# Up weights of expert pairs 1 to 7 split into a rounded and a rest part, multiplied in three fp32r products

## The diff under test

The w1 and w3 weights of pairs 1 to 7 are loaded a second time, by a DMA on GpSimd's queue that casts fp32 to fp32r (`whigh`); VectorE subtracts that rounded part from the fp32 weights (`low`, into three buffers `wlow`). The transposed x is split likewise (`xh3`, `xl3`). The up step of these pairs is xh·whigh + xl·whigh + xh·wlow in fp32r. Pair 0 and the shared expert stay as they were. `gg_s` gets a place of its own, and the new tiles lie in room that the earlier stages leave.

```diff
--- before.py
+++ after.py
@@ -65,6 +65,9 @@
 SHARED = PAIRS
 STEPS = PAIRS + 1
 AHEAD = (2, 3)
+
+PARTED = (1, 2, 3, 4, 5, 6, 7)
+LBUF = 3
 
 LN_EPS, RMS_EPS = 1e-5, 1e-6
 SENTINEL, TAKEN = -1e30, -2e30
@@ -171,6 +174,12 @@
         rs3sq = place("rs3sq", 1)
 
 
+        gg_s = place("gg_s", SDB * P)
+        xh3 = place("xh3", D, F32R).rearrange("p (k t) -> p k t", k=KD)
+        xl3 = place("xl3", D, F32R).rearrange("p (k t) -> p k t", k=KD)
+        whigh = {c: place(f"whigh{c}", UCOLS, F32R) for c in PARTED[0:3]}
+
+
         wshared = place("wshared", SWCOLS)
         wpair = [place(f"wpair{i}", PCOLS[i]) for i in range(PAIRS)]
 
@@ -190,8 +199,9 @@
         gl_f = place("gl_f", HB * P, F32R).rearrange("p (j t) -> p j t", j=HB)
         pexp = [place(f"pexp{i}", 4 * P).rearrange("p (r s n) -> p r s n", r=2, s=2) for i in range(PBUF)]
         pvT = place("pvT", VT * P)
-        gg_s = place("gg_s", SDB * P)
-        assert plan["at"] <= end
+        for c in PARTED[3:5]:
+            whigh[c] = place(f"whigh{c}", UCOLS, F32R)
+        assert plan["at"] <= end, (plan["at"], end)
         plan["at"] = end
 
 
@@ -209,8 +219,10 @@
         gt = [place(f"gt_{i}", DB * P).rearrange("p (j t) -> p j t", j=DB) for i in range(2)]
         gg = place("gg", GG_PAIRS * C2)
         g_s = place("g_s", SDB * P).rearrange("p (j t) -> p j t", j=SDB)
-        assert plan["at"] <= at
-        plan["at"] = at
+        whigh[6] = place("whigh6", UCOLS, F32R)
+        whigh[7] = whigh[1]
+        wlow = [place(f"wlow{i}", UCOLS, F32R) for i in range(LBUF)]
+        plan["at"] = max(at, plan["at"])
 
         def up_at(w, k):
 
@@ -261,6 +273,8 @@
             sem("s_shared"), sem("s_out"))
         s_ffn = [[sem(f"s_ffn{i}{h}") for h in "ab"] for i in range(3)]
         s_pair = [sem(f"s_pair{i}") for i in range(PAIRS)]
+        s_high = {c: sem(f"s_high{c}") for c in PARTED}
+        low_done, xh3_done, xl3_done = sem("low_done"), sem("xh3_done"), sem("xl3_done")
 
         ones_set, consts_set, pads_set, tg_ready = sem("ones_set"), sem("consts_set"), sem("pads_set"), sem("tg_ready")
         var_ready, rstd_ready, stats_done, ssq_done = sem("var_ready"), sem("rstd_ready"), sem("stats_done"), sem("ssq_done")
@@ -380,7 +394,19 @@
             nc.gpsimd.memset(g[:, HID:HB * P], 0.0).then_inc(g_pad, 1)
             to_units(2)
             ternary(2)
+
+            def load_high(c):
+
+                nc.gpsimd.dma_start(whigh[c], pairs_in[c][:, 0:UCOLS]).then_inc(s_high[c], 16)
+
+            for c in PARTED[0:3]:
+                load_high(c)
+            pool.wait_ge(down_done, 1)
+            for c in PARTED[3:6]:
+                load_high(c)
             rsqrt(3, 3)
+            pool.wait_ge(mup_done, 4)
+            load_high(7)
 
         @block.scalar
         def _(act):
@@ -461,6 +487,10 @@
             nc.scalar.preload_act_table_set("silu_and_others")
             act.wait_ge(xcT_done, 3)
             nc.scalar.copy(xr3[:, 0, :], ps[:, LN3_BANKS[0], 0:P]).then_inc(xr3_done, 1)
+            act.wait_ge(xcT_done, 4)
+            act.wait_ge(xr3_done, KD)
+            for k in range(KD):
+                nc.scalar.copy(xh3[:, k, :], ps[:, LN3_BANKS[k], 0:P]).then_inc(xh3_done, 1)
             act.wait_ge(rs3_ready, 1)
             act.wait_ge(gate_done, 1)
 
@@ -658,7 +688,20 @@
                 to = att[:, h0 * AD:(h0 + 4 * n) * AD].rearrange("p (r j d) -> p r j d", j=4, d=AD)
                 mark(nc.vector.tensor_tensor(to, ov[:, :, :, 0:AD], den.unsqueeze(3).broadcast_to([P, n, 4, AD]), ALU.mult))
 
+            def low(c, w):
+
+                dve.wait_ge(s_high[c], 16)
+                dve.wait_ge(s_pair[c], 16)
+                if w == 0 and c - LBUF in PARTED:
+                    dve.wait_ge(mup_done, 2 * (c - LBUF) + 2)
+                for k in range(KD):
+                    nc.vector.tensor_tensor(wlow[c % LBUF][:, up_at(w, k)], wpair[c][:, up_at(w, k)],
+                                            whigh[c][:, up_at(w, k)].bitcast(F32), ALU.subtract).then_inc(low_done, 1)
+
+            low(1, 0)
+            low(1, 1)
             turned(0)
+            low(2, 0)
             turned(1)
             divide(0)
             divide(1)
@@ -713,14 +756,23 @@
                 link(nc.vector.tensor_reduce(tsum, top[:, 0:TOPK], AX.X, ALU.add))
                 link(nc.vector.reciprocal(tsum, tsum))
                 nc.vector.tensor_scalar(prob, mask, tsum, None, ALU.mult).then_inc(prob_ready, 1)
+                low(2, 1)
 
 
             choose()
+            for k in range(KD):
+                dve.wait_ge(xh3_done, k + 1)
+                nc.vector.tensor_tensor(xl3[:, k, :], ps[:, LN3_BANKS[k], 0:P], xh3[:, k, :].bitcast(F32),
+                                        ALU.subtract).then_inc(xl3_done, 1)
             for c in range(STEPS):
                 if c:
                     first(c)
+                if c and c + 2 < SHARED:
+                    low(c + 2, 0)
                 if c < SHARED:
                     second(c)
+                if c and c + 2 < SHARED:
+                    low(c + 2, 1)
             dve.wait_ge(mdown_done, STEPS)
             nc.vector.scalar_tensor_tensor(x4, moe_acc, tgate[:, 3:4], x3, ALU.mult, ALU.add).then_inc(o_ready, 1)
 
@@ -939,6 +991,12 @@
                 if c == SHARED:
                     pe.wait_ge(s_shared, 16)
                     terms = [[(xr3[:, k, :], wshared[:, (w * KD + k) * HE:(w * KD + k + 1) * HE]) for k in range(KD)] for w in range(2)]
+                elif c in PARTED:
+                    pe.wait_ge(s_high[c], 16)
+                    if c == PARTED[0]:
+                        pe.wait_ge(xl3_done, KD)
+                    terms = [[(xp[:, k, :], whigh[c][:, up_at(w, k)]) for k in range(KD) for xp in (xh3, xl3)]
+                             + [(xh3[:, k, :], wlow[c % LBUF][:, up_at(w, k)]) for k in range(KD)] for w in range(2)]
                 else:
                     pe.wait_ge(s_pair[c], 16)
                     terms = [[(xr3[:, k, :], wpair[c][:, up_at(w, k)]) for k in range(KD)] for w in range(2)]
@@ -946,6 +1004,8 @@
                     pe.wait_ge(pr_done, c - 1)
                 for w in range(2):
                     for n, (a, b) in enumerate(terms[w]):
+                        if c in PARTED and n == 2 * KD:
+                            pe.wait_ge(low_done, 2 * KD * (c - PARTED[0]) + KD * (w + 1))
                         last = nc.tensor.matmul(hbank(c, w)[:, 0:HE if c == SHARED else C2], a, b, start=n == 0,
                                                 stop=n == len(terms[w]) - 1)
                     last.then_inc(mup_done, 1)
```

## The computation

```python
x = x + tanh(g_ffn[1]) * _L1_ffn_ref(_layernorm(x), gate_w, gate_b, w1_shared, w2_shared, w3_shared, w1_routed, w2_routed, w3_routed)

def _L1_ffn_ref(...):
    logits = einsum('ed,btd->bte', gate_w, x)
    scores = sigmoid(logits) + gate_b
    weights, indices = top_k(scores, 4)
    weights = weights / weights.sum(-1, keepdims=True)
    shared_out = silu(x @ w1_shared) * (x @ w3_shared) @ w2_shared
    router_probs = (weights[..., None] * one_hot(indices, 16)).sum(-2)
    h1 = einsum('btd,edc->btec', x, w1_routed)
    h2 = einsum('btd,edc->btec', x, w3_routed)
    h3 = silu(h1 * h2)
    experts_out = einsum('btec,ecd->bted', h3, w2_routed)
    return shared_out + einsum('bted,bte->btd', experts_out, router_probs)
```

## Baseline

| what | value |
|---|---|
| time, median of 3 runs | 87.88 us (87.67 to 88.19) |
| the profiled execution's own time | 87.4 us |
| its span on the slowest core (core 6) | 85.6 us |
| spans of the eight cores | 83.0 to 85.6 us |
| TensorE (PE) busy | 77.5 us, 91% of the span |
| VectorE (DVE) busy | 36.5 us, 43% |
| ScalarE (ACT) busy | 33.9 us, 40% |
| GpSimd (POOL) busy | 10.8 us, 13% |
| DMA | 13.93 MB; 315 to 344 GB/s from 20 to 45 us, then almost nothing |
| mixture of experts, core 6 | from 49.4 us to the end |
| longest idle of TensorE on core 2 | 3.31 us, up to 10.30 us; on core 6 it is 1.16 us there |
| mean granted TensorE clock | core 6: 1.000; core 2: 0.955 |

### One profiled run, no edit

One profiled execution on the slowest core, in us unless ns is written; L12 is line 12 of the kernel. 1 busy time (PEld: TensorE's weight loads), 2 busy tenths in 40 slices (PEclk: granted clock), 3 DMA queues, 4 the chain that ended last, 5 costly groups with the idle time before them and its releaser, 6 DMA issues.

```text
span 85.6 us, 1500 instructions; the slowest of 8 cores (83.0 to 85.6 us)
## 1 busy us (share of the span) xinstructions
PE 77.5 (91%) x581; PEld 62.5 (73%) x581; DVE 36.5 (43%) x102; ACT 33.9 (40%) x76; POOL 10.8 (13%) x28
## 2 busy tenths in 40 slices
PE   5879499999999969995999999999999999999970
PEld 5768298588899969974657976676768676779850
DVE  0220769579725975440036865442224040423120
ACT  5020254600791492436686123336062442435300
POOL 7020600445334500000000200000000000000000
DMA  1979999999999999999971000000000000000001
GB/s 36 192 179 354 323 301 312 317 326 334 352 342 362 299 348 329 337 345 350 339 284 77 0 0 0 0 8 0 0 0 0 0 0 0 0 0 0 0 0 61
DMA packets 3318, 13.93 MB, mean 163 GB/s; under 512 B 496, under 2 KB 880, under 8 KB 2544
## 3 DMA queue, kind: packets, MB, share of 16 engines
q1 hardware_dynamic: 3312, 13.84, 50.1%
HBM read 13.71 MB, written 0.13 MB: 162 GB/s over the span
## 4 chain that ended last, share of the span: by engine, by line
PE 75%; DMA 8%; DVE 6%; ACT 4%; issue 2%; SPq 1%; POOL 1%
PE ps L949 24%; PE ps L975 12%; DMA lags<-in_lags 8%; PE ps L732 6%; PE ps L820 5%; PE ps L755 5%; PE ps L880 3%; PE ps L965 3%; PE ps L746 3%; PE ps L848 3%; PE ps L771 2%; ACT pexp L460 2%; PE ps L894 1%; PE ps L765 1%; PE ps L738 1%
## 5 line engine op out<-in xcount | busy, mean ns | idle before, releaser
L949 PE MATMUL ps<-wpair,xr 128*128 128x352 f32 x64 | 20.2, 461 | 0.0
L949 PEld LDWEIGHTS ps<-wpair,xr 128*128 128x128 f32 x64 | 11.6, 190 | 5.3
L732 PE MATMUL ps<-ones 128*128 128x128 f32 x78 | 12.8, 316 | 1.1 <-DVE ones L561 1.1
L732 PEld LDWEIGHTS ps<-ones 128*128 128x128 f32 x78 | 11.7, 228 | 1.3 <-DVE ones L561 1.1
L975 PE MATMUL ps<-wpair,gt 128*128 128x256 f32 x44 | 10.8, 379 | 0.0
L975 PEld LDWEIGHTS ps<-wpair,gt 128*128 128x128 f32 x44 | 8.2, 190 | 2.0
L689 DVE TENSOR_TENSOR pr<-ps,s 128x352 f32<-128x352 f32 x8 | 4.2, 524 | 10.5 <-PE ps L949 10.5
L482 ACT ACTIVATE sg<-pr,rs3sq 128x352 f32<-128x352 f32 x8 | 4.7, 590 | 8.1 <-DVE pr L689 8.1
L540 DVE TENSOR_TENSOR weighed_s<-ps,lags 128x1024 f32<-128x1024 f32 (+7 forms) x8 | 5.5, 751 | 4.3 <-POOL lags L367 3.4
L699 DVE TENSOR_TENSOR gg<-sg,prob 128x352 f32<-128x352 f32 x8 | 4.2, 526 | 7.1 <-ACT sg L482 6.9
L393 ACT ACTIVATE tern<-wf 128x682 fp32r<-128x682 f32 (+1 forms) x6 | 4.8, 801 | 4.3 <-DMA wf<-in_w 4.3
(11 more groups left out here) (150 smaller groups left out, 108.2 us busy)
## 6 DMA issues: line engine op xcount, KB each, us to landing
wpair<-in_pairs SPq DMA_DIRECT2D x6, 1088.0 KB, 24.0
wpair<-in_pairs SPq DMA_DIRECT2D x2, 960.0 KB, 18.9
wf<-in_w SPq DMA_DIRECT2D x4, 341.0 KB, 8.5
wf<-in_w SPq DMA_DIRECT2D x2, 384.0 KB, 11.3
ctxp<-in_wkv SPq DMA_DIRECT2D x1, 640.0 KB, 10.5
wshared<-in_shared SPq DMA_DIRECT2D x1, 608.0 KB, 29.9
lags<-in_lags SPq DMA_DIRECT2D x1, 576.0 KB, 6.8
kbd<-in_apart SPq DMA_DIRECT2D x1, 320.0 KB, 7.1
```

The source lines that it names most:

```text
L732: nc.tensor.matmul(ps[:, bank, 0:cols].rearrange("p (r n) -> p r n", n=P), ones, ones.unsqueeze(1).broadcast_to([P, cols // P, P]), start= ...
L949: last = nc.tensor.matmul(hbank(c, w)[:, 0:HE if c == SHARED else C2], a, b, start=n == 0, stop=n == len(terms[w]) - 1)
```

## A guess before measuring

TensorE was taken to bound the kernel where the change acts: 87.9 us - 2.9 (faster up steps) + 3.0 (idle before pair 1) = 88.0 us, with 0.5 us allowed for the slowest core. Expected 88.5 us, from 86.8 to 91.5.

## Measured

Run time went up by 8.5%.

| what | before | changed |
|---|---|---|
| time, median of 4 runs | 87.89 us | 95.64 us (94.81 to 96.37) |
| ratio, with its 95% interval | | 1.0848 (1.0741 to 1.0955) |
| the profiled execution's own time | 87.4 us | 96.37 us |
| its span, slowest core | 85.6 us | 94.6 us (core 1) |
| VectorE busy | 36.5 us | 48.2 us |

Ratios are formed from undisturbed runs alone, so they need not equal the quotient of two medians. The changed kernel is slower by 8.5%, where 88.5 us and at most 91.5 us had been forecast.

The account below looks back on a forecast made before the run.

Parts of the forecast that it names:

- The bound of the part that was changed: From 49.75 us to the end TensorE bounds the kernel; first two up steps 4.83 us, each later one 2.37 us.
- The gain of the three fp32r products: Up step of pairs 1 to 7: twelve fp32r products take 1.95 us instead of 2.37, saving 2.9 us over seven.
- The idle before pair 1: TensorE waits for the low part of x, which VectorE forms after the router's prob: 3.0 us added.
- a case in which a subtraction takes 0.35 us: VectorE's subtractions on SBUF operands are faster, the idle before pair 1 shrinks to 2.3 us, time 87.2 us.
- The sum of these two, 88.0 us: Whole kernel: 87.9 - 2.9 + 3.0 = 88.0 us, with 0.5 us allowed for the slowest of eight cores.
- The failed step: Loads and subtractions off the path: VectorE 3.1 us a pair against TensorE's 3.6; pair 1's part lands by about 39 us.
- That the loads would end near 60 us: Weight loads gain 5.0 MB; at 340 GB/s that is 15 us more, ending near 60 us.
- The danger that the forecast did name, the clock: Behind the new TensorE idle, 7 us at half clock would cost 3.4 us, giving 91.5 us; chance three in ten.
- a slow casting queue would stall VectorE ahead of the attention: Casting queue runs slowly and stalls VectorE before the attention; costs about as much as the clock's 3.4 us.

## Afterwards

### Why the prediction was wrong

The changed kernel took 95.64 us, where 88.5 us and at most 91.5 us had been forecast. The main cause of the slowdown is VectorE's wait, in order, for the rounded weights of expert pairs 1 and 2, which a casting DMA on GpSimd's queue loads. Their subtractions were put ahead of and between the copies of the attention, and the parts landed at 42.3 and 48.7 us where VectorE stood ready at 38.6 and 44.4. The attention ended 5.5 us later, and behind the idle of 4.83 us that this made on TensorE its granted clock fell to 0.50. With those subtractions moved behind the attention the kernel took 88.12 us instead of 95.64; with them left in place and the loads of pairs 3 to 7 held back until pair 2's part had landed, 88.44 us.

- The bound of the part that was changed: TensorE, rightly. With the wait taken away the chain stays on it through the up steps, but for the stretch of VectorE before pair 1.
- The gain of the three fp32r products: forecast 1.95 us a step instead of 2.37; measured 1.92 to 1.94. Right, 3.0 us over seven steps.
- The idle before pair 1, for the low part of x: forecast 3.0 us, measured 2.60. A subtraction of 352 columns on VectorE lets the next one start 0.44 us later (four took 1.83 us, the last of them busy for 0.52), less than the 0.53 us that was reckoned. Right but for 0.4 us. The forecast also priced a case in which a subtraction takes 0.35 us, with an idle of 2.3 us and a time of 87.2 us; by its own terms (0.35 for 0.53, twice) that idle is 2.6 us and the time 87.6 us.
- The sum of these two, 88.0 us: what was measured once the wait was gone (88.12 and 88.44). But that is partly luck, as the sum leaves out the fall of the clock behind the idle. The fall cost some 1.5 us on the slowest core of the changed kernel, where all eight cores met it; in those two runs only four and six of eight did.
- The failed step: that the loads lie off the path, since "Pair 1's rounded part must land by about 39 us, issued near 30". The wait for it stands in the sum at nothing: when it would land was not worked out. The nine microseconds between were taken as enough for 0.72 MB beside a full queue; it took 12.6. And the part of pair 2, whose subtraction stands between the two copies of the attention and so was needed at 44.4 us, was not looked at. It landed 18.3 us after its issue, and the second copy began 5.1 us later than before (49.64 against 44.55 us), the first only 1.2. That the loads would end near 60 us was nearly right, but says nothing of when a single part lands.
- Why it took so long: a late start, and a shared load. In the changed kernel, beside the full queue of the pairs, the first packet of the casting queue moved 4.6 us after the issue. From 36 us to the second landing at 48.7 us the two queues took turns packet for packet, 326 of the casting queue and 325 of the other, but the casting queue's packets are smaller (5.1 KB against 7.7), so it moved 1.66 of 4.15 MB, 40%. The Trainium skill's page "DMA: Bandwidth & Descriptors", section "Queues, rings and completion order", says that each DMA engine goes round-robin between the queues that have work, a packet at a time. The trace agrees, by these two counts. With the DMA engines empty the first part still needed 7.3 us from its issue. The same page of the Trainium skill, section "Anatomy of one DMA", fits a load on this path with 2.0 us and its bytes at 436 GB/s, an estimate of 3.7 us for 0.72 MB. The last rounded part, issued alone and with the engines nearly to itself, comes near it with 4.3 us; the first, with two more issued right behind it, does not.
- The DMA engines spend no more time on a byte that is cast: 5.05 MB took 17.2% of their time and 13.84 MB took 46.7%.
- The danger that the forecast did name, the clock: it fell, behind two idles instead of one. With both idles of TensorE filled by products of ones, and all waits left, the kernel took 91.87 us against 95.07 for the changed kernel beside it: 3.2 us. That a slow casting queue would stall VectorE ahead of the attention was named too, but priced at about 3.4 us in all; moving the subtractions behind the attention gave back 7.5 us, with the clock's part in it.
- The change as an idea was sound: with the rounded parts loaded first and the low part of x formed ahead of the router's choice, the kernel took 85.25 us against 87.72 for the kernel before beside it, ratio 0.9804 (0.9665 to 0.9942).

### What to carry to other kernels

When work of a later stage is put into an engine's idle time, list for each piece the time at which its data lands, worked out with the bytes already queued and the share that its queue gets, and set it against the time at which the next instruction of the engine's own stage is due. An engine in order hands the lateness of such data on to whatever stands behind it, and on TensorE's side the idle can be paid again by the clock. Two edits are worth trying first: move the filler behind the stage that it would delay, or hold back the loads that are not needed yet.

### What the runs showed of the hardware

- An idle of 2.60 us on TensorE was followed by a granted clock of 0.50 on all eight cores of the changed kernel. On its slowest core this began some 0.8 us after the work had, and lasted about 3 us. The same idle, in the kernel with the subtractions moved, had a fall behind it on four of eight cores (on the slowest it began ahead of the work), and in the kernel with the loads held back on six; on the others the clock stayed at 1.00. So an idle of this length may or may not cost its core some 1.5 us; what decides it, these runs do not show. Behind the idle of 4.83 us the clock stayed at 0.50 for about 6.5 us. The Trainium skill's page "TensorE: Matmul & The Clock Gate", section "What's actually happening", calls the throttled level the default, which activity releases. The traces agree in part: the falls told here came with or behind an idle, and the clock rose again while TensorE worked, but at the start of the span, before the first product, the granted clock is shown as 1.00.
- A casting load issued from GpSimd on empty DMA engines moved nothing for 2 us, and landed its 0.72 MB 7.3 us after the issue, with two more of its kind queued behind it; between the pairs' loads its first packet moved after 4.6 us and it took 12.6. Issued alone it landed after 4.3.
- Two DMA queues with work took turns packet for packet (326 and 325 from 36 to 48.7 us), so the one with the smaller packets got 40% of the bytes.
- fp32r products of 352 columns, each with a new 128x128 weight load of 0.19 us beside it, run at 0.16 us apiece at the 2.4 GHz level, 1.92 to 1.94 us for twelve: the weight load stays hidden.
